# Graph layer over a 10000 x 10000 matrix: left-over columns loaded with piece 0, twelve pieces per row block instead of nine

### Which function is being tuned?

```
h   = item_feat @ W_item.T + b_item          # (10000, 128)
b   = x @ W_user.T + b_user                  # (10000, 128)
y   = x + relu(adj @ h + b)                  # adj is (10000, 10000) float32
out = (y - mean(y)) / sqrt(var(y) + 1e-5)    # along the 128 features
```

### Which lines change?

A block comes in twelve pieces of 6 or 7 tiles, in four buffers of 7 tiles (before: three of 9). The 78 tiles still have 18 in whole parts, 48 in P parts and 12 in D parts, now in 30 parts (27 before), of which six hold one tile. The slots are eight places of three tiles and two of one. The left-over columns are now the first 16 of a row, and the first DMA of piece 0 brings them with its own columns; VectorE transposes them out of the piece's buffer. The block of x comes and goes by one DMA instead of two. The steps for x and for the block before stand at other places in the order.

```diff
-RAWS = 3
-TURNS = 9
+RAWS = 4
+SLOTS = 8
+ONES = 2
 HIGHS = 5
 PART = 3
-PIECE = 9
+PIECE = 7
 KINDS = [
-    [("W", 3), ("P", 3), ("P", 3)], [("D", 3), ("P", 3), ("P", 3)], [("P", 3), ("W", 2), ("P", 3)],
-    [("D", 3), ("W", 3), ("P", 3)], [("P", 3), ("W", 3), ("P", 3)], [("D", 3), ("W", 2), ("P", 3)],
-    [("P", 3), ("W", 3), ("P", 3)], [("D", 3), ("P", 3), ("P", 3)], [("P", 3), ("W", 2), ("P", 3)],
+    [("W", 3), ("P", 3)], [("D", 3), ("W", 1), ("P", 3)], [("P", 3), ("W", 1), ("P", 3)], [("W", 3), ("P", 3)],
+    [("P", 3), ("P", 3)], [("D", 3), ("W", 1), ("P", 3)], [("D", 3), ("W", 1), ("P", 3)], [("W", 3), ("P", 3)],
+    [("P", 3), ("P", 3)], [("D", 3), ("W", 1), ("P", 3)], [("P", 3), ("W", 1), ("P", 3)], [("W", 3), ("P", 3)],
 ]
-EARLY = (22, 24, 26)
+EARLY = (26, 28)
+FIRST_LOADS = (12, 17, 21, 25)
 LAG = 2
+X_LOAD = 6
+TURN_X = 6
+ADD_X = 10
+COPY_X = 8
+TURN_BACK = 1
+DEVIATION = 5
+NORMALISE = 9
+STATS_AFTER = 13
+SCALE_AFTER = 21
+LOW_LEFT_AFTER = 5
...
+    ENDS = [sum(1 for p in PARTS if p[0] <= k) for k in range(NPC)]
+    AHEAD = [Q if k % RAWS == 0 else 0 for k in range(NPC)]
+    BIG = [p for p in range(NP) if PARTS[p][3] - PARTS[p][2] > 1 or ONES == 0]
+    ONE = [p for p in range(NP) if p not in BIG]
+    SLOT_OF = [BIG.index(p) % SLOTS if p in BIG else SLOTS + ONE.index(p) % ONES for p in range(NP)]
+    BEFORE = [max([b - NP for b in range(NP) if SLOT_OF[b] == SLOT_OF[p]] + [b for b in range(p) if SLOT_OF[b] == SLOT_OF[p]])
+              for p in range(NP)]
...
+        TILES = SLOTS * PART + ONES
+        sb("slots", [P, TILES, G, Q])
+        adjT = nc.alloc_sbuf_tensor_at("adjT", [P, TILES, G, Q], FP32, offset=base)
+        lows = nc.alloc_sbuf_tensor_at("lows", [P, TILES, G, Q], FP32R, offset=base)
         raw = [sb(f"raw{s}", [P, G, PIECE * Q]) for s in range(RAWS)]
...
-        left = sb("left", [P, G, Q])
...
+        def place(p):
+            lo = SLOT_OF[p] * PART if SLOT_OF[p] < SLOTS else SLOTS * (PART - 1) + SLOT_OF[p]
+            return lo, lo + PARTS[p][3] - PARTS[p][2]
...
         def load_piece(eng, k, row, rows, quarters):
             s, b0, nb = PIECES[k]
             for q in quarters:
-                col = s * COLS + STRIDE * q + Q * b0
-                eng.dma_start(raw[k % RAWS][Q * q:Q * (q + 1), 0:rows // Q, 0:nb * Q],
-                              adj[bass.ds(row, rows), col:col + nb * Q].rearrange("(g i) c -> i g c", i=Q)
+                col = LEFT + s * COLS + STRIDE * q + Q * b0
+                more = LEFT if k == 0 and q == 0 else 0
+                eng.dma_start(raw[k % RAWS][Q * q:Q * (q + 1), 0:rows // Q, AHEAD[k] - more:AHEAD[k] + nb * Q],
+                              adj[bass.ds(row, rows), col - more:col + nb * Q].rearrange("(g i) c -> i g c", i=Q)
                               ).then_inc(raw_loaded[k % RAWS], 16)
...
-            def load_left(row, rows, n, par):
-                sp.dma_start(left[Q * par:Q * (par + 1), 0:rows // Q, 0:LEFT],
-                             adj[bass.ds(row, rows), MAIN:N].rearrange("(g i) c -> i g c", i=Q)
-                             ).then_inc(left_loaded[par], 16)
             def load_block(row, rows, n, par):
                 for k in range(NPC):
-                    wait(sp, turned, (n * NPC + (k - RAWS + 1)) * 3)
-                    if k == 0 and not is_first(n):
-                        load_left(row, rows, n, par)
+                    old, nb = (k - RAWS, n) if k >= RAWS else (k - RAWS + NPC, n - 1)
+                    if k >= RAWS or not is_first(n):
+                        sp.wait_ge(turned, nb * NP + ENDS[old])
                     load_piece(sp, k, row, rows, (0, 1))
-                    if k == 2 and is_first(n):
-                        sp.wait_ge(left_zeroed, 1)
-                        load_left(row, rows, n, par)
-                    if k == 4:
+                    if k == X_LOAD:
                         if isinstance(n, int) and n < 2:
                             sp.wait_ge(h_low_done, NS)
-                        wait(sp, stored[par], (n - par) * 16)
-                        for lo, hi in row_runs(0, rows):
-                            sp.dma_start(xy[par][lo:hi, :, :],
-                                         x[bass.ds(row + lo * X, (hi - lo) * X), :].rearrange("(p t) f -> p t f", t=X)).then_inc(x_loaded[par], 16)
+                        wait(sp, stored[par], (n - par) * 8)
+                        sp.dma_start(xy[par][0:rows // X, :, :], x[bass.ds(row, rows), :].rearrange("(p t) f -> p t f", t=X)).then_inc(x_loaded[par], 16)
...
+            nc.gpsimd.memset(raw[0][0:Q, :, 0:Q - LEFT], 0.0).then_inc(ahead_zeroed, 1)
...
+                    dst = adjT[:, place(p)[0]:place(p)[1], 0:g, :]
+                at = AHEAD[k]
+                nc.vector.transpose(dst, raw[k % RAWS][:, 0:g, at + lo * Q:at + hi * Q].rearrange("p g (b i) -> p b g i", i=Q)).then_inc(turned, 1)
...
-            def turn_left(n, rows, par):
-                g = rows // Q
-                dve.wait_ge(left_loaded[par], per_pair(n, par))
+            def turn_left(n, rows):
+                g = rows // Q
+                if is_first(n):
+                    dve.wait_ge(ahead_zeroed, 1)
                 wait(dve, xT_copied, n)
-                nc.vector.transpose(left_turn[:, 0:g, :], left[Q * par:Q * (par + 1), 0:g, :]).then_inc(left_turned, 1)
+                nc.vector.transpose(left_turn[:, 0:g, :], raw[0][0:Q, 0:g, 0:Q]).then_inc(left_turned, 1)
...
+                    if not (is_first(n) and p < ENDS[0]):
                         turn_part(p, rows, n)
+                        if p == 0:
+                            turn_left(n, rows)
                     if p in LOW_AFTER:
                         low_part(LOW_AFTER[p], rows, n)
-                    if p == 5:
-                        turn_left(n, rows, par)
-                    if p == 14:
+                    if p == LOW_LEFT_AFTER:
                         low_left(n, rows)
-                        if not is_first(n):
-                            add_and_stats(n - 1, ROWS, 1 - par)
-                    if p == 20 and not is_first(n):
+                    if p == STATS_AFTER and not is_first(n):
```

More of the change, by code:

```diff
@@ L41, in gnn_layer @@
     COLS = NQ * STRIDE
-    MAIN = SECTIONS * COLS
-    LEFT = N - MAIN
+    LEFT = N - SECTIONS * COLS
     FULL = N // ROWS
@@ L72, in gnn_layer @@
     GROUPS = [(p, PIECES[k][0], PIECES[k][1] + lo, hi - lo) for p, (k, _, lo, hi) in enumerate(PARTS)]
-    PER_SECTION = NP // SECTIONS
+    IN_SECTION = [sum(1 for g in GROUPS if g[1] <= s) for s in range(SECTIONS)]
     assert 0 < LEFT <= Q and NB % 2 == 0 and TAIL % X == 0
-    assert NPC % RAWS == 0 and NP % TURNS == 0 and NS % HIGHS == 0 and all(len(kinds) == 3 for kinds in KINDS)
+    assert NPC % RAWS == 0 and len(BIG) % SLOTS == 0 and NS % HIGHS == 0 and (ONES == 0 or len(ONE) % ONES == 0)
+    assert all(AHEAD[k] + nb * Q <= PIECE * Q for k, (_, _, nb) in enumerate(PIECES)) and all(kinds[-1][0] == "P" for kinds in KINDS)
     assert sum(nb for _, _, nb in PIECES) == SECTIONS * WIDTH and max(LOW_AFTER) < NP
@@ L90, in gnn_layer @@
         base = -(-nc.sbuf_base // 32) * 32
-        sb("slots", [P, TURNS, PART, G, Q])
-        adjT = nc.alloc_sbuf_tensor_at("adjT", [P, TURNS, PART, G, Q], FP32, offset=base)
-        lows = nc.alloc_sbuf_tensor_at("lows", [P, TURNS, PART, G, Q], FP32R, offset=base)
+        TILES = SLOTS * PART + ONES
+        sb("slots", [P, TILES, G, Q])
+        adjT = nc.alloc_sbuf_tensor_at("adjT", [P, TILES, G, Q], FP32, offset=base)
+        lows = nc.alloc_sbuf_tensor_at("lows", [P, TILES, G, Q], FP32R, offset=base)
         raw = [sb(f"raw{s}", [P, G, PIECE * Q]) for s in range(RAWS)]
@@ L130, in gnn_layer @@
         FEAT_SLOT = 2
[L131 to L134, removed]
+        TILE = G * Q
+        slots_flat = adjT[:, :, :, :].rearrange("p b g i -> p (b g i)")
+        FEAT_AT = [FEAT_SLOT * PART * TILE + s * WIDTH * P for s in range(SECTIONS + 1)]
+        feat = [slots_flat[:, FEAT_AT[s]:FEAT_AT[s + 1]].rearrange("p (b f) -> p b f", f=P) for s in range(SECTIONS)]
         featT = [t[:, 0:PART * P].rearrange("p (b f) -> p b f", f=P) for t in (xT, actT)]
@@ L140, in gnn_layer @@
         h_left_ps = y_ps[:, P:2 * P]
[L141 to L145, removed]
+        staging = slots_flat[:, PART * TILE:PART * TILE + 5 * P]
+        w_nat = staging[:, 0:2 * P].rearrange("p (w f) -> p w f", w=2)
+        feat_left = staging[:, 2 * P:3 * P]
+        featT_left = staging[:, 3 * P:4 * P]
+        h_left_stage = staging[:, 4 * P:5 * P]
         h_stage = [t[:, 0:PART, :] for t in xy]
@@ L153, in gnn_layer @@
         raw_loaded = [sem(f"raw_loaded{s}") for s in range(RAWS)]
-        left_loaded = [sem(f"left_loaded{s}") for s in range(2)]
         ident_step = sem("ident_step")
@@ L157, in gnn_layer @@
         left_split_zeroed = sem("left_split_zeroed")
-        left_zeroed = sem("left_zeroed")
+        ahead_zeroed = sem("ahead_zeroed")
         wT_done = sem("wT_done")
```

(96 more changed lines are left out.)

### What did one profiled run look like?

The page is one execution under the profiler, slowest core; times in us unless marked ns, Lnnn a source line. Parts: engine busy times, 40 slices in busy tenths (PEclk is TensorE's granted clock), DMA queues, the critical chain, the costliest instruction groups (busy, mean ns, idle before and its releaser), DMA issues.

```text
span 1269.5 us, 16733 instructions
## 1 busy us (share of the span) xinstructions
PE 1200.0 (95%) x4779; PEld 854.5 (67%) x4779; DVE 1078.8 (85%) x931; ACT 681.7 (54%) x632; POOL 1110.0 (87%) x348
## 2 busy tenths in 40 slices
PE   7799999999999999999999999999999999999996
PEld 7567766676767666666666767666666666666775
DVE  3898888989898979897979797979797989898985
ACT  5555555555455545555555555455545464555554
POOL 4899888989898989888898989888989898989895
PEclk9899999999999999999999999999999999999999
DMA  9999999999999999999999999999999999999994
GB/s 222 344 357 342 335 341 335 342 347 345 338 340 350 335 341 341 342 341 323 338 338 348 334 338 344 326 327 331 339 333 330 342 337 342 334 339 351 330 254 110
DMA packets 399583, 416.59 MB, mean 328 GB/s; under 512 B 23562, under 2 KB 394554, under 8 KB 399558
## 3 DMA queue, kind: packets, MB, share of 16 engines
q1 hardware_dynamic: 209897, 210.91, 55.1%
q10 hardware_dynamic: 189661, 205.37, 51.5%
HBM read 411.10 MB, written 5.12 MB: 328 GB/s over the span
## 4 chain that ended last, share of the span: by engine, by line
POOL 50%; issue 20%; DMA 12%; PE 8%; DVE 5%; SPq 2%; ACT 1%; ACTq 0%; POOLq 0%; DVEq 0%
POOL lows L326 50%; DMA raw<-in_adj_dram 12%; PE acc L392 8%; DVE adjT L590 3%; SPq L262 2%; ACT high L536 1%; DVE d_ps L590 0%; ACTq L269 0%; PE d_ps L352 0%; DVE lows L596 0%; DVE stats L618 0%; PE acc L428 0%; DVE y_ps L615 0%; POOLq L325 0%; PE y_ps L384 0%
## 5 line engine op out<-in xcount | busy, mean ns | idle before, releaser
L326 POOL TENSOR_TENSOR lows<-adjT,high 128x1536 fp32r<-128x1536 f32 (+1 forms) x320 | 1088.4, 3436 | 125.7 <-ACT high L536 124.5
L590 DVE STREAM_TRANSPOSE adjT<-raw 128x1536 f32<-128x1536 f32 (+2 forms) x460 | 733.4, 1640 | 97.9 <-DMA raw<-in_adj_dram 91.9
L536 ACT ACTIVATE high<-adjT 128x1536 fp32r<-128x1536 f32 (+1 forms) x320 | 467.3, 1461 | 513.5 <-issue 236.4
L392 PE MATMUL acc<-high,h_high 128*128 128x512 f32 (+1 forms) x1200 | 519.1, 434 | 0.0
L392 PE MATMUL acc<-high,h_low 128*128 128x512 f32 (+1 forms) x1200 | 463.1, 387 | 0.0
L392 PE MATMUL acc<-lows,h_high 128*128 128x512 f32 (+1 forms) x1200 | 342.0, 393 | 50.7 <-POOL lows L326 50.2
L392 PE MATMUL acc<-adjT,h_full 128*128 128x512 f32 (+1 forms) x720 | 325.4, 583 | 0.0
L392 PEld LDWEIGHTS acc<-lows,h_high 128*128 128x128 f32 x1200 | 217.9, 188 | 120.4 <-POOL lows L326 78.2
L392 PEld LDWEIGHTS acc<-high,h_high 128*128 128x128 f32 x1200 | 225.9, 188 | 77.9 <-issue 32.6
L392 PEld LDWEIGHTS acc<-high,h_low 128*128 128x128 f32 x1200 | 225.8, 188 | 73.7 <-issue 31.6
L392 PEld LDWEIGHTS acc<-adjT,h_full 128*128 128x128 f32 x720 | 134.3, 189 | 110.9 <-issue 100.5
(11 more groups left out here) (51 smaller groups left out, 242.8 us busy)
## 6 DMA issues: line engine op xcount, KB each, us to landing
raw<-in_adj_dram ACTq DMA_DIRECT2D x228, 576.0 KB, 10.7
raw<-in_adj_dram SPq DMA_DIRECT2D x228, 576.0 KB, 10.2
raw<-in_adj_dram SPq DMA_DIRECT2D x114, 512.0 KB, 9.7
raw<-in_adj_dram ACTq DMA_DIRECT2D x114, 512.0 KB, 10.3
xy<-in_x_dram SPq DMA_DIRECT2D x19, 240.0 KB
out_dram<-xy ACTq DMA_DIRECT2D x19, 240.0 KB
raw<-in_adj_dram ACTq DMA_DIRECT2D x12, 324.0 KB, 8.4
raw<-in_adj_dram SPq DMA_DIRECT2D x12, 324.0 KB, 6.8
```

The lines of the kernel that those rows point to most:

```text
L326: nc.gpsimd.tensor_tensor(lows[:, t, :, 0:g, :], adjT[:, t, :, 0:g, :], high[s % HIGHS][:, :, 0:g, :].bitcast(FP32), ALU.subtract).then_in ...
L392: return nc.tensor.matmul(total, weights, moving[:, 0:g, :].rearrange("p g i -> p (g i)"), start=first, stop=final)
L536: nc.scalar.activation(high[s % HIGHS][:, :, 0:g, :], source, ACT.Copy).then_inc(high_done, 1)
L590: nc.vector.transpose(dst, raw[k % RAWS][:, 0:g, lo * Q:hi * Q].rearrange("p g (b i) -> p b g i", i=Q)).then_inc(turned, 1)
```

### How fast was the old version?

| | |
|---|---|
| median of three runs | 1269.79 us (1253.24 to 1283.14) |
| profiled execution, and its span | 1271.3 us, 1269.5 us |
| busy: PE, POOL, DVE, ACT | 95%, 87%, 85%, 54% |
| granted TensorE clock, mean | 0.995 |
| DMA | 416.59 MB in 399583 packets, 328 GB/s over the span |
| chain that ended last, largest shares | POOL 50%, issue 20%, DMA 12%, PE 8%, DVE 5% |

### What was expected?

It took PE, GpSimd and the DMA to be all near their limits in a block of about 62 us. It counted 1.3 us gained a block, 20 x 1.3 = 26 us; 1270 - 26 gave about 1243 us, range 1208 to 1295.

### Did it help?

New time over old: 0.965, so faster.

| | before | after |
|---|---|---|
| median | 1275.56 us (1253.24 to 1283.14) | 1216.91 us (1216.13 to 1218.17) |
| ratio, 95% interval | | 0.965 (0.954 to 0.976) |
| profiled span | 1269.5 us | 1214.2 us |
| one block, mean of 16 (from load of x to load of x) | 62.3 us | 59.0 us |

The change makes the kernel 3.5% faster, and its runs nearly equal. The kernel before scatters by several per cent (1244.65 to 1292.51 us over all its runs here), and each ratio leaves out runs that are over 1.5% slower than the fastest of their kernel, so that ratios aren't quite quotients of medians.

What follows compares the result with a forecast made beforehand.

Steps and rivals of the forecast that it cites:

- the dips in the DMA rate beside this load: Steady part, DMA: rate dips beside the separate left-over load cost 2.5 to 3 us a block, 50 to 60 us over 20.
- a third more packets: DMA loads of the pieces: packets of 832 bytes on average instead of 1109, taken to cost some 1 us a block.
- GpSimd and TensorE take back whatever exceeds 2 to 3 us: Steady block: DMA gains beyond 2 to 3 us are lost to GpSimd (subtractions, 56 us a block) and PE (95% busy).
- The sum, 1.3 us a block and 26 us in all: Whole kernel: net gain counted as 1.3 us a block, 20 x 1.3 = 26 us, from 1270 to about 1243 us.
- VectorE's extra 0.3 us: VectorE: three more transposes a block, about 0.3 us, for which it was said to have room.
- The way it would have been slower: Piece loads at the 512-byte stage's fixed packet cost: near 315 GB/s, block 65 us, about 1320 us; slower by over 2%: 0.19.

### Why was the prediction right, and too small?

The main cause: the separate load of the 16 left-over columns, 512 packets of 64 bytes a block on SyncE's queue, held that queue up. With this load merged into the first piece alone, nine pieces and three buffers kept, the kernel took 1228.4 us where before took 1274.2; the whole change took 1216.9. With the separate load kept and all the rest changed, one of four runs took 1230.7 us and the others 1335 to 1385: the four buffers can cover for the load; why three of four runs were so much slower is open.

The forecast was 1243 us, with a range from 1208 to 1295 that is wide enough for no change as well; faster by over 2% had a chance of 0.48.

- **That the dips in the DMA rate beside this load cost 2.5 to 3 us a block, and go with it: right.** Merged alone, a block fell from 62.3 to 59.7 us, by 2.6. The dip is a queue held up rather than engines kept busy by small packets: behind the load ScalarE's queue moved 0.40 MB in 2 us, hardly more than the usual 0.38, and SyncE's 0.05; and the 512 packets, at an estimated 14 ns each, are under 0.5 us of the engines' time. The Trainium skill, "DMA: Bandwidth & Descriptors", "Specifications", says that below 512 bytes the DMA reads, modifies and writes. No run here shows whether it does, or separates the size of the packets from the extra DMA; why the queue stays held up is open.
- **That a third more packets cost some 1 us a block: off the path.** Stretches without a dip move 371 to 380 GB/s with 832 bytes a packet, 385 with 1109. At 371 a block's 21.0 MB need 57 us, below the 59.0 that a block takes, and VectorE's waits for pieces are 0.2 us in 1050.
- **That GpSimd and TensorE take back whatever exceeds 2 to 3 us: right.** TensorE was busy 1007.1 us of 1050 before, 59.8 us of a block's 62.3, and it is busy 1049.4 after, with 0.4 us of waiting for low halves. GpSimd is busy 988.0 and waits 62 for ScalarE. The chain that ended last goes through GpSimd from 300 to 500 us and through TensorE alone from 600 to 648, and a block takes 59 us in both; no run shows which of the two would have to be faster first.
- **The sum, 1.3 us a block and 26 us in all: the step that failed.** It measured 62.3 - 59.0 = 3.3 us a block in the steady part, and 59 us between the medians. The DMA's cost of more packets, 1 us, and VectorE's extra 0.3 us were subtracted from the gain as if the engines ran one after another. They run side by side, and both stayed under TensorE's 59.0 us. The sum that fits is the largest of the engines' needs (TensorE 59 to 60 us, the DMA 57, GpSimd's subtractions 56), not the gain less all costs. The load merged alone gave 2.6 us of the 3.3; the other 0.7 came with the pieces, the buffers and the order together.
- **The way it would have been slower, packets of 832 bytes at 315 GB/s: refuted** by the 371 to 380 measured. (The 315 lies on a straight line between its two rates, 233 GB/s at 512 bytes and 385 at 1109; a fixed cost of a packet, which it names, would give 325 from the same two.) It was taken from the start, where the stretch from 20 to 30 us moved 233 GB/s, in packets of 692 bytes on average (2.33 MB in 3367) rather than of 512. From 10 to 20 us only SyncE's queue was at work there, at 238 GB/s, and one queue nearly alone in the steady part moved about as much (248 GB/s, by packets of about 1 KB), so a single queue can give such a rate without a price of the packet size. It isn't all of that stretch, though: from 24 to 28 us both queues moved bytes, 0.21 and 0.68 MB, at 221 GB/s. What a 512-byte packet costs is not shown.
- **What the prediction didn't see: the buffers.** With three of them, all else as after, the twelve pieces took 1275.2 us, as long as before; with four, 1216.9. The prediction gave no term to the buffers.

### What carries over to other kernels?

Look at each DMA queue's own megabytes wherever the rate dips while the engines look busy: here a small, finely cut load on one of two balanced queues cost the time that its queue was held up, far more than its packets took, and merging it into a neighbouring load gave that back. If you make pieces smaller, keep as many bytes under way, that is, use more buffers. Where several engines are near their limits, work out what each needs for a block and take the largest; here costs below it didn't show in the time.

### What did the runs show of the hardware?

- Two queues moved 371 to 385 GB/s together in stretches without a dip, with packets of 832 bytes and of about 1 KB. One moved 238 alone (512-byte packets) and 248 nearly alone (about 1 KB). The engines' share was 109% or more either way: this share doesn't tell the two apart. The Trainium skill, "DMA: Bandwidth & Descriptors", "Issuing engines are not separate DMA queues", says that issuing on several engines saves only the time on the sequencers. These traces differ from that, and the measurement decides; no run here issues the same loads from one engine alone.
- A load of 512 packets of 64 bytes held its queue at 0.05 MB in 2 us, though its packets took under 0.5 us of the 16 engines' time (estimated from 386 packets at 34.8% of the engines in 1 us).
- Two runs of one program can differ by 12.5% with nothing changed: the kernel after with the left-over load put back took 1230.7 us once and 1385.0 another time, and within one execution changed from 60 to 71 us a block. The cause is open.
